# Side work of TensorE moved behind the down products, learning operand with the slot index innermost, shift matrix copied from the identity

## The edit

It has four parts. (1) TensorE's side work (row transposes, logits, peaks) follows the down products instead of preceding them in the dense and the shared steps. With it go one-step shifts on VectorE and ScalarE, VectorE's homes of transposed rows come ahead of its unit product, and the sums of lot 1 and their norm move into the first shared steps; GpSimd begins its own additions only after lot 0 is normalized. (2) The learning operand has the same layout in memory, but its operations now walk it with the slot index innermost, so the writes are contiguous. (3) The shift matrix is filled by 20 small copies out of the f16 identity in place of three affine selects over 128 x 1600. (4) GpSimd's building of `pick` and all that follows it wait until the similarities of all images are out.

```diff
@@ -63,6 +63,10 @@
 W2C_PIECES = E1 // 2
 GLU_PIECES = W13_PIECES + W2C_PIECES
 LOOKS = 2 * NE * BLOCK // CHUNK
+SCALES1 = GLU_PIECES + 1
+GLU_SPLITS = SCALES1 + 3
+WIDE_LOOKS = GLU_SPLITS + 1 + GLU_PIECES
+SCALES2 = WIDE_LOOKS + LOOKS + 2
 RAW_RING = 3
 EARLY, LATE = 12 * HALVES, 6 * HALVES
...
         spare = sb("spare", [P, (KC + 1) * C + 2 * (FD + C) + C])
-        learn = spare[:, 0:CHOICES * PARTS * SLOT_TILES // 2].bitcast(F16).rearrange("p (c v q) -> p v q c", v=PARTS, c=CHOICES)
+        learn = spare[:, 0:CHOICES * PARTS * SLOT_TILES // 2].bitcast(F16).rearrange("p (c v q) -> p c v q", v=PARTS, c=CHOICES)
         conv_w = spare[:, 0:KC * C].rearrange("p (k n) -> p k n", k=KC)
         vol_w = spare[0:OFFSETS + 1, KC * C:(KC + 1) * C]
...
@@ -385,7 +389,7 @@
 
         def row_tile(m):
 
-            for g, first in ((1, 1), (2, 7), (3, 14)):
+            for g, first in ((1, 2), (2, 7), (3, 14)):
                 if first <= m < first + LOT:
                     return g * LOT + m - first
             return None
@@ -594,22 +598,20 @@
             link(pool.iota(iota_m[:], pattern=[[P, TILES]], base=0, channel_multiplier=0, allow_small_or_imprecise_dtypes=True))
             link(pool.iota(iota_t[:], pattern=[[1, SLOT_TILES]], base=0, channel_multiplier=0, allow_small_or_imprecise_dtypes=True))
 
+            near = ident16[:].rearrange("p (a b) -> p a b", b=COLS)
+            sel = shift[0:KEYS].rearrange("p (w q c r) -> p w q c r", w=QROWS, q=COLS, c=CS)
+            for row in range(QROWS):
+                for cc in range(CS):
+                    lo, hi = max(0, PAD - cc), min(COLS, COLS + PAD - cc)
+                    last = pool.tensor_copy(sel[:, row, lo:hi, cc, :], near[0:KEYS, row:row + CS, lo + cc - PAD:hi + cc - PAD].rearrange("p r q -> p q r"))
+            link(last)
+            pool.sem_inc(consts, 1)
+
+            pool.wait_ge(gram_out, IMAGES)
             for part in range(3):
                 rows = pick[32 * part:32 * part + 32]
                 link(pool.affine_select(out=rows, in_=rows, compare_op=ALU.not_equal, fill=1.0, base=0,
                                    pattern=[[-1, NE], [0, P]], channel_multiplier=1))
-
-            sel = shift[0:KEYS]
-            link(pool.affine_select(out=sel, in_=sel, compare_op=ALU.not_equal, fill=1.0, base=PAD,
-                                    pattern=[[-COLS, QROWS], [-1, COLS], [-1, CS], [-COLS, CS]], channel_multiplier=1))
-
-            link(pool.affine_select(out=sel, in_=sel, compare_op=ALU.is_ge, fill=0.0, base=-PAD,
-                                    pattern=[[0, QROWS], [1, COLS], [1, CS], [0, CS]], channel_multiplier=0))
-            link(pool.affine_select(out=sel, in_=sel, compare_op=ALU.is_ge, fill=0.0, base=COLS - 1 + PAD,
-                               pattern=[[0, QROWS], [-1, COLS], [-1, CS], [0, CS]], channel_multiplier=0))
-            pool.sem_inc(consts, 1)
-
-
             pool.wait_ge(small_in, 16 * 11)
             link(pool.memset(bias3[:], 0.0))
             link(pool.tensor_copy(bias3[0:96], bias_f[0:96]))
...
@@ -660,6 +662,7 @@
                 pool.indirect_dma_start(out=y_d, out_offset=bass.IndirectOffsetOnAxis(ap=dest[:, t:t + 1], axis=0),
                                         in_=glu_y[:, t % Y_RING], in_offset=None).then_inc(scattered[t % Y_RING], 16)
 
+            pool.wait_ge(normed_ok[1], 1)
             for lo in range(LOT, TILES, 2):
                 g, half = lo // LOT, lo % LOT // 2
                 pool.wait_ge(y_in[g], 32)
@@ -669,11 +672,11 @@
                     pool.tensor_tensor(xt, xt, y, ALU.add).then_inc(x_pool, 1)
                     pool.wait_ge(x_pool, lo - LOT + k + 1)
             pool.wait_ge(learn_hot, 1)
-            wide_q = (P, SLOT_TILES, CHOICES)
-            pool.tensor_tensor(learn[:, 0], learn[:, 2], token_no[:].unsqueeze(1).broadcast_to(wide_q), ALU.mult)
-            pool.tensor_tensor(learn[:, 1], learn[:, 2], gate2[:, 0].unsqueeze(1).broadcast_to(wide_q), ALU.mult).then_inc(learn_hot, 1)
+            wide_q = (P, CHOICES, SLOT_TILES)
+            pool.tensor_tensor(learn[:, :, 0], learn[:, :, 2], token_no[:].unsqueeze(2).broadcast_to(wide_q), ALU.mult)
+            pool.tensor_tensor(learn[:, :, 1], learn[:, :, 2], gate2[:, 0].unsqueeze(2).broadcast_to(wide_q), ALU.mult).then_inc(learn_hot, 1)
...
@@ -840,8 +843,8 @@
                     softmax0(1)
                 if n in (19, 20, 21):
                     comb_rows(n - 18)
-                if 0 <= n - UNITS0 - 15 < GLU_PIECES:
-                    glu_hi(n - UNITS0 - 15)
+                if 0 <= n - UNITS0 - GLU_SPLITS < GLU_PIECES:
+                    glu_hi(n - UNITS0 - GLU_SPLITS)
                 units_hi0(n)
 
             def root(i, g, turn):
@@ -954,10 +957,10 @@
             shared_home(LOT - 1)
             for m in range(SHARED_STEPS):
                 gelu_shared(m)
-                shared_hi(m)
                 t = row_tile(m - 1)
                 if t is not None:
                     rows_hi(2, t)
+                shared_hi(m)
                 t = row_tile(m - 2)
                 if t is not None:
                     shared_home(t)
...
+                if k == SCALES1 + 2:
                     glu_scales(2, 4, pow2_1, scale1, unscale1, float(C * C), scales1_ok)
-                if 16 <= k < 16 + GLU_PIECES:
-                    glu_lo(k - 16)
-                if 28 <= k < 28 + LOOKS:
-                    raw_look(2 * GLU_PIECES + k - 28, k - 28)
-                if k == 28 + LOOKS:
+                if 0 <= k - GLU_SPLITS - 1 < GLU_PIECES:
+                    glu_lo(k - GLU_SPLITS - 1)
+                if 0 <= k - WIDE_LOOKS < LOOKS:
+                    raw_look(2 * GLU_PIECES + k - WIDE_LOOKS, k - WIDE_LOOKS)
+                if k == WIDE_LOOKS + LOOKS:
                     dve.wait_ge(raw_done, 2 * GLU_PIECES + LOOKS)
                     dve.wait_ge(bias_peak, 1)
                     nc.vector.tensor_reduce(peak[:, 0:2], peaks[:, 0:LOOKS].rearrange("p (v c) -> p v c", v=2), AX.X, ALU.max)
                     nc.vector.tensor_copy(peak[:, 2:3], peak_b[:]).then_inc(peak_ok, 1)
-                if k == 28 + LOOKS + 1:
+                if k == SCALES2 + 1:
                     widen(3, 4, 3, peaks_T)
-                if k == 28 + LOOKS + 2:
+                if k == SCALES2 + 2:
                     scales()
 
             def sums(g):
...
@@ -1355,11 +1358,15 @@
                     logits0_home(n - LOT, n)
                 if 1 <= n and n + SPLIT_AHEAD - 1 < UNITS0:
                     weights_lo(n + SPLIT_AHEAD - 1)
+                if LOT <= n < TILES:
+                    rows_home(0, n, xnT[:, n // LOT, :, :, n % LOT * P:(n % LOT + 1) * P], 6)
+                raw_side(n)
+                if g >= 0 and off in (10, 13, 16, 19):
+                    t = g * LOT + (off - 10) // 3
+                    if t >= 2:
+                        dve.wait_ge(n_lg, TILES + t - 1)
+                    rows_home(1, t, x16T[:, t % 2], 4 + 2 * (g % 2))
                 units0(n)
-                if LOT <= n + LATER - 2 < TILES:
-                    t = n + LATER - 2
-                    rows_home(0, t, xnT[:, t // LOT, :, :, t % LOT * P:(t % LOT + 1) * P], 6)
-                raw_side(n)
                 units_lo0(n)
                 if n in (8, 12, 16):
                     softmax0_in(n - LOT, n)
-                        if t >= 2:
-                            dve.wait_ge(n_lg, TILES + t - 1)
-                        rows_home(1, t, x16T[:, t % 2], 4 + 2 * (g % 2))
                     if off == 20:
                         choose1(g, 5 + 2 * (g % 2))
 
...
-            wide_q = (P, SLOT_TILES, CHOICES)
+            wide_q = (P, CHOICES, SLOT_TILES)
 
             def learnings(i):
 
-                link(nc.vector.tensor_tensor(learn[:, 2], iota_t[:].unsqueeze(2).broadcast_to(wide_q),
-                                             slot_pf[:, 1].unsqueeze(1).broadcast_to(wide_q), ALU.is_equal))
-                nc.vector.tensor_tensor(learn[:, 0], learn[:, 2], token_no[:].unsqueeze(1).broadcast_to(wide_q), ALU.mult)
+                link(nc.vector.tensor_tensor(learn[:, :, 2], iota_t[:].unsqueeze(1).broadcast_to(wide_q),
+                                             slot_pf[:, 1].unsqueeze(2).broadcast_to(wide_q), ALU.is_equal))
+                nc.vector.tensor_tensor(learn[:, :, 0], learn[:, :, 2], token_no[:].unsqueeze(2).broadcast_to(wide_q), ALU.mult)
 
             def learnings_shared():
-                nc.vector.tensor_tensor(learn[:, 2], iota_t[:].unsqueeze(2).broadcast_to(wide_q),
-                                        slot_pf[:, 1].unsqueeze(1).broadcast_to(wide_q), ALU.is_equal).then_inc(learn_hot, 1)
+                nc.vector.tensor_tensor(learn[:, :, 2], iota_t[:].unsqueeze(1).broadcast_to(wide_q),
+                                        slot_pf[:, 1].unsqueeze(2).broadcast_to(wide_q), ALU.is_equal).then_inc(learn_hot, 1)
 
             def learnings_gates(i):
```

(68 more changed lines are left out.)

## The program it belongs to

```
x = x + relu(conv([LN(x), vol(LN(x))]))    # vol: 25 similarities of a pixel with its 5x5 neighbours
t = t + moe0(LN(t))   # 16 experts, top 8, 192 units, silu(g) * u, computed for all tokens and experts
x = x + moe1(LN(x))   # 8 experts, top 2, exact gelu(x w1) * (x w3) -> w2, 256 units
t = t + moe2(LN(t))   # 8 experts, top 2, 1024 units, tanh gelu, biases, plus one shared expert of the same size
```

## Baseline

| | |
|---|---|
| median of three runs | 1212.94 us |
| profiled execution | 1210.89 us, span 1209.1 us |
| TensorE matmul busy | 978.0 us (81%) |
| VectorE busy | 715.9 us (59%) |
| GpSimd busy | 399.7 us (33%) |
| ScalarE busy | 463.4 us (38%) |
| conv and similarities | about 0 to 135 us |
| dense experts, 96 steps | about 150 to 566 us |
| slot search and learning operand, first time | about 575 to 612 us |
| first routed part | about 612 to 740 us |
| shared expert, 32 steps | about 763 to 880 us |
| second learning operand | about 876 to 906 us |
| wide routed tiles | about 906 us to the end |

### Profiler output for the unedited kernel

One profiled execution on the slowest core, in us unless ns is written; L12 is line 12 of the kernel. 1 busy time (PEld: TensorE's weight loads), 2 busy tenths in 40 slices (PEclk: granted clock), 3 DMA queues, 4 the chain that ended last, 5 costly groups with the idle time before them and its releaser, 6 DMA issues.

```text
span 1209.1 us, 19897 instructions
## 1 busy us (share of the span) xinstructions
PE 978.0 (81%) x6829; PEld 625.7 (52%) x6829; DVE 715.9 (59%) x1322; ACT 463.4 (38%) x688; POOL 399.7 (33%) x324
## 2 busy tenths in 40 slices
PE   0689479899999999997068883678827999999996
PEld 0545246555566565554035551345514776777764
DVE  7846568749578667765857675645694333332332
ACT  0121366533454333333037772536613332333321
POOL 8600033333233233322037773300052333334332
PEclk9955589999999999999569997789868999999998
DMA  8400031146466676530216646013203122222221
GB/s 279 128 0 1 0 89 56 59 141 195 125 192 190 188 204 196 183 117 19 79 48 204 216 158 202 29 40 105 92 18 96 29 43 37 44 37 37 43 32 22
DMA packets 65596, 120.09 MB, mean 99 GB/s; under 512 B 10163, under 2 KB 35944, under 8 KB 65507
## 3 DMA queue, kind: packets, MB, share of 16 engines
q1 hardware_dynamic: 54275, 98.40, 26.7%
q0 software_dynamic: 11232, 20.46, 7.6%
HBM read 101.91 MB, written 16.91 MB: 98 GB/s over the span
## 4 chain that ended last, share of the span: by engine, by line
PE 37%; issue 26%; DVE 15%; POOL 13%; DMA 4%; ACT 3%; SPq 0%; POOLq 0%; DVEq 0%; ACTq 0%
POOL h L639 10%; PE ps L1673 8%; PE ps L1674 7%; PE ps L1675 7%; PE ps L1668 4%; POOL hT L646 2%; DVE R L1450 2%; PE ps L1736 1%; PE ps L2101 1%; DVE hT L1550 1%; POOL answers_by_choice L660 1%; DVE R L1052 1%; PE ps L1965 1%; PE ps L2054 1%; PE ps L2056 1%
## 5 line engine op out<-in xcount | busy, mean ns | idle before, releaser
L639 POOL TENSOR_TENSOR h<-h,R 128x512 f32<-128x512 f32 x96 | 132.1, 1376 | 379.9 <-ACT h L787 274.4
L1673 PE MATMUL ps<-R 128*128 128x512 f16 (+1 forms) x448 | 157.5, 363 | 16.4 <-DVE R L1221 9.8
L1674 PE MATMUL ps<-R 128*128 128x512 f16 (+1 forms) x448 | 157.2, 362 | 0.0
L1675 PE MATMUL ps<-R 128*128 128x512 f16 (+1 forms) x448 | 157.0, 362 | 0.0
L793 ACT ACTIVATE hT<-h 128x512 f16<-128x512 f32 x96 | 60.4, 629 | 186.7 <-DVE h L1250 157.0
L1250 DVE TENSOR_TENSOR h<-ps,h 128x512 f32<-128x512 f32 x96 | 66.1, 688 | 104.1 <-POOL h L639 103.6
L690 POOL DMA_INDIRECT out_tokens<-ybuf,token x39 | 61.9, 1586 | 165.4 <-DVE ybuf L1648 162.5
L977 ACT ACTIVATE h<-ps,unscale 128x1024 f32<-128x1024 f32 x39 | 43.5, 1115 | 182.6 <-PE ps L1675 182.6
L1673 PE MATMUL ps<-R,hT 128*128 x390 | 106.4, 273 | 2.8 <-DVE h L1506 1.1
L1861 PE MATMUL ps<-R,hT 128*128 128x256 f16 x384 | 105.5, 275 | 3.4 <-DVEq L1160 1.6
L1674 PE MATMUL ps<-R,hT 128*128 x390 | 106.3, 273 | 0.0
(11 more groups left out here) (329 smaller groups left out, 2142.4 us busy)
## 6 DMA issues: line engine op xcount, KB each, us to landing
R<-weights_by_expert SPq DMA_DIRECT2D x192, 128.0 KB, 3.0
spare<-in_w SPq DMA_DIRECT2D x44, 512.0 KB, 3.9
R<-in_w SPq DMA_DIRECT2D x44, 512.0 KB, 4.0
R<-in_wgu SPq DMA_DIRECT2D x32, 192.0 KB, 6.3
R<-answers_by_choice SPq DMA_DIRECT2D x8, 512.0 KB, 7.6
R<-in_wd SPq DMA_DIRECT2D x8, 384.0 KB, 6.4
X<-in_x SPq DMA_DIRECT2D x4, 512.0 KB, 5.7
R<-in_w2c SPq DMA_DIRECT2D x4, 512.0 KB, 4.4
```

The lines of the kernel that those rows point to most:

```text
L639: pool.tensor_tensor(s_gate[:, b], s_gate[:, b], combs[:, n % RING], ALU.mult).then_inc(m_comb, 1)
L1673: nc.tensor.matmul(out, a_hi, w_hi, start=start, stop=False)
L1674: nc.tensor.matmul(out, a_hi, w_lo, start=False, stop=False)
L1675: return nc.tensor.matmul(out, a_lo, w_hi, start=False, stop=stop)
```

## On the chip

The kernel now needs 4.6% less time.

The changed kernel took 1156.21 us, the median of four runs (1153.48 to 1158.07), against 1211.83 us for the kernel before in the same measurement. The ratio is 0.9538, with a 95% interval of 0.9511 to 0.9564: about 56 us less. The prediction had 1168 us, a fall of 45 us.

The account below looks back on a forecast made before the run. TensorE was taken to stand idle in three places and to be the bound in the long dense stage. Gains of 17 + 12 + 12 + 5 = 46 us, less a little, gave 1168 us, range 1156 to 1183 us.

Parts of the forecast that it names:

- Learning operand, first time: Four VectorE operations of 5.6 us on the chain fall to about 1.4 us each with contiguous writes: 17 us gained.
- Learning operand, second time: VectorE's 5.55 us operation becomes 1.4 us, GpSimd's three 3.4 us each: about 12 us, or 4 if GpSimd ignores the stride.
- First stage: Short copies and bias work put off let first images start some 8 us earlier and shorten later ones: 12 us gained.
- Order in the dense stage: TensorE is busy 48.5 of 50 us in the dense stage, so only small waits go: 2 us gained.
- Order in the shared stage: TensorE's new order gains another 3 us at the start and inside the shared steps.
- The way to the other side: Broadcast operand makes the walk slow, copies cost more than selects, 96 dense steps lose 0.2 us each: about 1225 us; slower: 0.02.
- the little taken off for a lower granted clock: Over the whole kernel, the 46 us gain shrinks a little for a lower granted clock and work moved beside the conv.

## Afterwards

### Why the prediction missed by 12 us, point by point

The main cause of the faster kernel (1156.2 us against 1211.8) is that VectorE and GpSimd no longer make TensorE stand still in three places, and that the shared stage was put in a better order: the first stage ended 23.1 us earlier, the two learning operands gave 16.5 and 12.0 us, the shared stage 23.1 us. The dense stage took 22.1 us more and hid that much of it. The prediction had 1168 us. Putting parts back shows each: with the old strided walk of the learning operand the kernel took 1184.6 us instead of 1156.2, with the old order of the shared stage 1177.7 us, with GpSimd's bias work beside the first images again 1165.9 us, and with the old order of the dense stage 1139.0 us.

**Learning operand, first time: right.** The prediction took the strided writes as the cost of the four VectorE operations of 5.6 us and the contiguous seats' 1.1 us for 1024 elements as the rate, got 1.4 us an operation and 17 us in all. It was 1.47 us and 16.5 us. The price of the old walk was its writes, 234 bytes apart (3 x 39 values of two bytes): the bytes, the layout and the matrix product that reads them stayed. In the first of the four operations the write alone was strided, and it fell from 5.61 to 1.47 us like the others. The Trainium skill says, in "SBUF — State Buffer", section "Door 1: The DMA port swizzle", that SBUF has lines of 16 bytes and that each access which goes to a new line pays a penalty. The trace agrees as far as it goes, with 5.6 us for writes 234 bytes apart and 1.47 us for writes side by side; no run here varies the distance, so the size of a line is not shown.

**Learning operand, second time: right size, the path not quite.** Predicted were 12 us, with VectorE's one operation at 1.4 us and GpSimd's three at 3.4 us each, for which TensorE waits. GpSimd took 2.7 to 3.3 us, and the next weight load into the operand's place started 12.0 us sooner after its first operation. The chain to that load goes through VectorE, though: its seats beside GpSimd's operations fell from 12.2 to 6.4 us for two, and the two operations ahead of them from 6.6 to 3.9 us. With the old walk put back the kernel took 28.4 us more for both times together.

**First stage: right mechanism, half the size.** The step that failed is "let the first images start some 8 us earlier and shorten the later ones by a little under 1 us each", 12 us in all; it put too low what VectorE pays beside GpSimd. It was 23.1 us. VectorE's first feature operations started at 14.11 instead of 20.78 us and took 1.56 instead of 12.31 us, so the first four were done 17 us earlier, not 8. The four alone gave 10.7 us of that, as the prediction's own rows had it (12.31 us against 4 x 0.41 us). One row ahead of them was left out of the estimate: a VectorE product of 128x16 values that began at 16.05 us and took 4.70 us, nearly to the end of the select that ran from 15.63 us for 5.27 us. After the change it took 0.18 us. By these rows VectorE pays for the length of the GpSimd instruction that it meets: beside copies with a mean of 322 ns its four operations took 0.39 us each. The later pairs, which had taken 2.6 to 3.6 us beside the bias work, fell to 0.73 us and gave the rest. The 0.41 us that the prediction read as an operation "without a neighbour" was beside one: GpSimd ran a product of 2.61 us from 37.02 us on, and the operation, which reads PSUM, was not held up by it. With the copies kept and GpSimd's bias work put back beside the images, TensorE's product with the shift matrix, behind the similarities, moved from 34.2 to 43.4 us; that leaves 14 us of the 23.1 for the copies, by subtraction. The Trainium skill has the rule behind what VectorE pays in "SBUF — State Buffer", section "Who interferes with whom": VectorE and GpSimd share a pair of ports, and where an instruction of VectorE needs it (a two-port mode, or two inputs from SBUF beside a GpSimd instruction that reads SBUF), whoever comes first holds it for its whole instruction. The trace agrees, with 4.70 us beside a select of 5.27 us against 0.18 us, and also in that VectorE's operations that read PSUM stayed at 0.41 us beside GpSimd.

**Order in the dense stage: wrong sign.** The prediction counted 2 us gained, since TensorE is busy 48.5 of 50 us in the middle of the stage. That is true of the middle. The step that failed is "only small waits go": it puts the cost of the new order at nothing. It leaves out the first 16 steps, where VectorE carries splits of the weights, rows and homes of rows besides its two unit operations, and where every step moved later on one engine can end on another's path. The home of the rows, VectorE's copy of the transposed rows out of PSUM, went to the next step, and transpose, ScalarE's high half of the rows, its units and VectorE's low units followed it around, in 5.65 us a step instead of 4.4. With this home alone put back the kernel took 1143.5 us and the stage 412.3 us instead of 427.3; with the whole order put back it took 1139.0 us and the stage 407.7 us, 405.2 being that of the kernel before. So the reordering of the dense stage as a whole is a loss here, though some waits in it did become shorter: the rows' wait in later lots went from 8.1 to 3.1 us in total.

**Order in the shared stage: right sign, far too small.** The step that failed is "another 3 us at the start and inside the shared steps". The choice of two came 23.1 us earlier after the first rows. The trace of before held a number for it: 13 waits of row transposes, 17.0 us, with the down products behind them; after the change three waits, 2.4 us. With TensorE's order alone put back the kernel took 1166.0 us, with all of the order 1177.7 us; so the larger half was on VectorE, ScalarE and GpSimd. And with TensorE's order alone put back the transposes waited only 1.0 us: it was VectorE's rows ahead of its low units and the other steps off TensorE that made them ready in time. Of the 23.1 us, 2.4 are not this stage's order, since with all of it put back the stage took 102.35 us against 104.76 before, at a granted clock of 0.92 against 0.87.

**The way to the other side: one part of three came.** The strongest way to a slower kernel had the broadcast operand as the cost of the walk, the copies dearer than the selects, and 0.2 us lost in each dense step. The first two were refuted (1.47 us an operation; 5.38 us of copies against 15.9 us of selects). The third was right in size, 22.1 us over 96 steps being 0.23 us each, but for another reason and not evenly: 17 us of it fell in steps 4 to 15. Its sum does not close either: 0.2 us in 96 steps are 19 us, which added to 1213 us give 1232 us, and the 7 us of gains that make it 1225 us are in no term.

**The sum.** Two missed terms of the order, -22 and +23 us, cancel to within 1 us where 5 us were expected, so what is left is nearly the 11 us of the first stage. That the prediction came within 12 us is luck in this: with the dense stage left in its old order the kernel took 1139.0 us, 29 us under it. Another 2.9 us, gained from the seats to the shared stage, were in no term. And the little taken off for a lower granted clock had the wrong sign: over the span the clock was 0.913 after and 0.899 before.

### What to carry to other kernels

Ask the waits of each stage by itself before an order is changed: the new order gave 21.5 us in the stage whose transposes waited 17 us at the head of TensorE's queue, while that of the stage where TensorE was already busy lost time, some 5 us of it (412.3 against 407.7 us for the stage) even with the ring opened. Then try the order of one engine alone: with TensorE's put back in the better stage the kernel lost 9.8 us, but the transposes waited only 1.0 us, so their waits had gone by the order of the other engines. When work is moved a step later on one engine, follow what it releases around the other engines until it comes back; if the sum around the ring is longer than a step, the ring is the new step. Keep GpSimd's instructions short, or away, while VectorE feeds the critical path, and walk an operand so that the writes are contiguous, even if its layout must stay.

### What the runs showed of the hardware

- Beside selects of 5.3 us on GpSimd, a VectorE product of 128x16 values took 4.70 us (0.18 us without), and four operations of 128x256 took 12.31 us (1.56 us beside twenty copies of 0.3 us). In the run with the bias work beside the images, pairs of them took 2.5 to 3.9 us instead of 0.73 us.
- Writes of f16 values 234 bytes apart took 5.6 us for 1248 elements per partition on VectorE, against 1.47 us next to each other. On GpSimd it was 5.9 to 6.5 us against 2.7 to 3.3 us, both beside a busy VectorE.
- VectorE's seats, 1.1 us each when alone, took 6.1 us each beside GpSimd's 6 us operations and 3.2 us each beside its 3 us operations: they, too, go by the neighbour's instruction length.
- Eighteen dense steps that began 25.3 us earlier kept their distances to 0.01 us, when the order of all engines was the same.
